# A two-layer graph convolution on one core: sums stored by relation, later loads, layer 2's bias added by VectorE, loops written out, and transposes of the identity at the ends of the layers

## The chip, the cores and the metric

The kernel runs on one core of a Trainium2 chip. The metric is the device time of one execution in microseconds (us), the median of several. In the rows, PE is TensorE (PEld its weight loads), DVE is VectorE, ACT is ScalarE, POOL is GpSimd and SP is SyncE. A name with a q behind it (SPq, DVEq) is the engine's queue or sequencer.

## What is computed

There are 3125 nodes with 128 features in fp32, and 50,000 edges, sorted by destination. Each edge has a source, a destination, one of 4 relations and a weight.

```python
h = jnp.maximum(_layernorm(x, axis=-1), 0.0)
ew = (edge_weight - edge_weight.min()) / (edge_weight.max() - edge_weight.min() + 1e-08)

def _rgcn_conv(x, src, dst, edge_type, edge_weight, W, root, bias):
    xj = x[src]
    m = 0
    for r in range(4):
        m = m + (edge_type == r)[:, None] * (xj @ W[r])
    m = m * edge_weight[:, None]
    return segment_sum(m, dst, num_segments=3125) + x @ root + bias

h = relu(_rgcn_conv(h, src, dst, edge_type, ew, W1, root1, b1))
h = _rgcn_conv(h, src, dst, edge_type, ew, W2, root2, b2)
out = x + h
```

## The kernel before, in words

The order of the sums is turned round: for each node and relation the rows of the sources are summed first, with their weights, and these sums are multiplied by `W[r]` afterwards.

**Tiles, groups, laps.** The edges are cut into tiles of 128. Four tiles are a group, four groups (slots 0 to 3) are a lap, and a layer has 24 laps (0 to 23) and then groups 96 and 97, the last of them with three tiles. Two tiles share a window of 24 neighbouring destination nodes, with 4 relations each: 96 columns.

**Rows of the sources.** For most tiles POOL fetches the 128 source rows by an indirect DMA (`gather_tile`, L329) into the group's slot, after ACT has copied the indices there (`place_index`, L406). One tile of each of the slots 1 to 3 comes by matmul instead, in layer 1 from lap 2 on and in layer 2 from lap 0 on: ACT takes the three columns of sources (`place_cols`, L415), PE spreads them over all partitions (`spread_sources`, L907), DVE compares them with the node numbers in six pieces (`build_piece`, L627), PE multiplies these one-hots with the rows of all nodes, split in two parts (`gather_piece`, L892), and DVE joins the parts (`join_parts`, L638). Groups 0 to 3 of layer 1 are fetched from x itself, since they don't need the stored rows of the layer norm (L324, 16 gathers).

**Sums.** ACT builds for each tile a matrix of weights, 128 edges x 96 columns (`build_select`, L421 and L428). PE multiplies the fetched rows with it (`sum_window`, L857), and DVE adds a window's result to `sums` (`add_window`, L608). In `sums` the four relations of a node lie beside each other.

**Blocks.** When 128 nodes are done, PE transposes their rows (`turn_rows`, L921), multiplies them with the root matrix (L927), after a matmul of one row for the bias (L925), and adds the product of the block's sums with the four `W[r]` (`relations`, L947; the sums are the weights that PE loads, with a step of 4 columns). In layer 1 ACT applies the ReLU (`new_block`, L451), SP stores the block and refills its sums with zeros from a tile (`store`, L301 and L304), and the parts for layer 2 are made (L455, L646). In layer 2 DVE adds x (`result_block`, L652) and SP stores it. The last two blocks of a layer use banks of their own.

**What sets the order.** It is written out by hand, for each engine apart; engines wait for each other by semaphores. PE's code has no loops there, while DVE (laps 3 to 22), ACT (laps 2 to 23) and POOL (from the first lap with matmuls) run theirs in a hardware loop. A slot's gathers wait until ACT has placed the indices, and this waits until PE has summed what the slot held. Layer 2's gathers wait until all blocks of layer 1 are stored. At the end of each layer a flag says whether the edges were as regular as the windows suppose (`if_irregular`, L235); with these inputs they are, and the other way is never taken. Each engine reads the flag.

**The start.** SP loads x and the constants, ACT issues the loads of the edge tables. `sums` is cleared in four parts, by POOL, DVE, ACT and a DMA (L284, L319, L461, L715). The layer norm goes in five chunks from DVE to ACT and back. Once at the end of lap 1 of layer 1, DVE tests the regularity (`edge_regularity`, L587 to L594).

## Time and profile before

| | |
|---|---|
| median of 3 runs | 852.15 us (852.0 to 854.39) |
| the profiled execution | 852.26 us |
| its span in the trace | 850.3 us |
| PE busy | 794.6 us, 93% of the span |
| DVE, ACT, POOL busy | 662.5, 594.9, 612.2 us |

The span is shorter than the time by 1.96 us, which lie around the program's instructions. Busy time is when an engine works on an instruction; waits for semaphores and the sequencer's work between two instructions are not in it. The chain of waits is followed back from the last instruction, at each step to what released it.

### The profile page before, as it was taken

To read this page: it belongs to the slowest core of one execution; us is meant where nothing else is said; L and a number is where in the kernel's file an instruction comes from. 1 tells how busy PE (TensorE), PEld (TensorE's weight loads), DVE (VectorE), ACT (ScalarE), POOL (GpSimd) and SP (SyncE) were. 2 spreads that over 40 slices of the span, in tenths; PEclk is the share of its full clock that TensorE was granted. 3 is DMA by queue.
4 is the path that set the end of the run, shared out by engine and by line. 5 is a ranking of instruction groups with operands and counts; after the bars stand their busy time and mean duration, and the time that the engine had idled before them with its cause. 6 is when DMAs were issued, how large, how long until landed. Compare 5 with 4: busy or idle time off the path is not lost.

```text
span 850.3 us, 21304 instructions
## 1 busy us (share of the span) xinstructions
PE 794.6 (93%) x5945; PEld 764.4 (90%) x5945; DVE 662.5 (78%) x998; ACT 594.9 (70%) x1923; POOL 612.2 (72%) x651
## 2 busy tenths in 40 slices
PE   0568999999999999999978999999999999999997
PEld 0468999999999999999978999999999999999997
DVE  7657788788778878887748887888788778878872
ACT  7776777777777777777667776776677677666762
POOL 7676777777777777777727777777777777777773
PEclk9999999999999999999989999999999999999999
DMA  8322222222222222222212222222222222222221
GB/s 309 105 53 62 76 69 69 81 69 69 67 82 69 68 82 70 68 67 84 69 52 54 54 60 56 57 59 56 56 57 59 56 57 59 56 57 56 59 57 37
DMA packets 36877, 59.68 MB, mean 70 GB/s; under 512 B 11812, under 2 KB 22288, under 8 KB 36688
## 3 DMA queue, kind: packets, MB, share of 16 engines
q0 software_dynamic: 20608, 42.25, 19.1%
q1 hardware_dynamic: 15632, 15.81, 5.4%
q8 instruction: 51, 0.84, 0.4%
q10 hardware_dynamic: 576, 0.70, 0.3%
q14 instruction: 10, 0.08, 0.0%
HBM read 45.95 MB, written 4.84 MB: 60 GB/s over the span
## 4 chain that ended last, share of the span: by engine, by line
PE 73%; DVE 12%; issue 5%; DVEq 3%; POOL 2%; ACT 2%; DMA 1%; ACTq 0%; POOLq 0%
PE gather_ps L892 24%; PE window_ps L857 15%; PE edge_ps L892 14%; DVE source_onehot L627 10%; PE block_ps L947 10%; PE other_block_ps L907 5%; PE block_ps L927 2%; PE block_ps L925 2%; POOL h_rows L324 2%; DVEq L598 1%; DVE sums L608 1%; DVEq L608 1%; ACT select L428 1%; DVE gathered L638 1%; ACT select L421 1%
## 5 line engine op out<-in xcount | busy, mean ns | idle before, releaser
L329 POOL DMA_INDIRECT gathered<-rows,slot_index x628 | 593.8, 945 | 220.2 <-issue 198.9
L627 DVE TENSOR_TENSOR source_onehot<-other_block_ps,constants_sb 128x1664 fp32r<-128x1664 f32 (+1 forms) x276 | 497.6, 1818 | 36.2 <-PE other_block_ps L907 30.4
L428 ACT ACTIVATE select<-select,weight,minus_weight 128x96 f32<-128x96 f32 x766 | 295.5, 456 | 38.6 <-ACT select L421 36.6
L892 PE MATMUL gather_ps<-parts,source_onehot 128*128 128x256 f32 x2300 | 309.7, 288 | 0.3 <-DVE source_onehot L627 0.3
L892 PEld LDWEIGHTS gather_ps<-parts,source_onehot 128*128 128x128 f32 x2300 | 284.8, 191 | 0.5 <-DVE source_onehot L627 0.5
L421 ACT ACTIVATE select<-constants_sb,key 128x96 f32<-128x96 f32 x766 | 225.0, 364 | 0.0
L857 PE MATMUL window_ps<-select,gathered 128*128 128x96 f32 x1532 | 199.9, 274 | 4.7 <-ACT select L428 2.7
L857 PEld LDWEIGHTS window_ps<-select,gathered 128*128 128x128 f32 x1532 | 189.9, 194 | 6.0 <-issue 4.8
L608 DVE TENSOR_TENSOR sums<-sums,window_ps 128x96 f32 x392 | 98.5, 251 | 102.9 <-PE window_ps L857 70.4
L892 PE MATMUL edge_ps<-parts,source_onehot 128*128 128x256 f32 x1150 | 162.2, 293 | 6.8 <-DVE parts L646 3.5
L892 PEld LDWEIGHTS edge_ps<-parts,source_onehot 128*128 128x128 f32 x1150 | 145.6, 194 | 15.6 <-DVE source_onehot L627 11.9
L406 ACT COPY slot_index<-src_sb 128x4 int32 (+1 forms) x192 | 36.6, 193 | 113.8 <-PE window_ps L857 113.4
L947 PE MATMUL block_ps<-W_sb,sums 128*128 128x128 f32 x368 | 93.2, 396 | 0.0
L947 PEld LDWEIGHTS block_ps<-W_sb,sums 128*128 128x128 f32 x368 | 89.4, 327 | 0.0
L638 DVE TENSOR_REDUCE gathered<-gather_ps 128x128 f32<-128x256 f32 x92 | 38.7, 420 | 32.3 <-PE gather_ps L892 31.4
L907 PE MATMUL other_block_ps<-constants_sb,source_cols 128*128 128x128 f32 x276 | 43.6, 297 | 11.7 <-DVE source_onehot L627 5.9
L907 PEld LDWEIGHTS other_block_ps<-constants_sb,source_cols 128*128 128x128 f32 x276 | 35.9, 197 | 17.8 <-issue 12.2
L415 ACT CAST source_cols<-src_sb 128x3 f32 (+1 forms) x46 | 8.9, 194 | 37.2 <-PE block_ps L947 32.6
L451 ACT ACTIVATE h_rows<-block_ps 128x128 f32 (+1 forms) x23 | 6.4, 278 | 30.8 <-PE block_ps L947 30.8
L927 PE MATMUL block_ps<-root_sb,block_cols 128*128 128x128 f32 x92 | 22.5, 326 | 0.0
L925 PE MATMUL block_ps<-b_sb,ones 1*128 1x128 f32 x92 | 22.2, 321 | 0.0
L857 PE MATMUL window_ps<-select,h_rows 128*128 128x96 f32 x32 | 7.7, 428 | 13.0 <-ACT h_rows L401 10.6
(85 smaller groups left out, 212.1 us busy)
## 6 DMA issues: line engine op xcount, KB each, us to landing
gathered<-rows,slot_index POOLq DMA_INDIRECT x628, 2.5
sums<-zeros SPq DMA_DIRECT2D x24, 256.0 KB, 2.9
x_sb<-x_blocks SPq DMA_DIRECT2D x5, 320.0 KB, 8.2
sums<-sums SPq DMA_DIRECT2D x1, 1600.0 KB, 12.5
rows<-h_rows SPq DMA_DIRECT2D x5, 320.0 KB, 6.4
rows<-h_rows SPq DMA_DIRECT2D x24, 64.0 KB
out_rows<-h_rows SPq DMA_DIRECT2D x24, 64.0 KB
W_sb<-W SPq DMA_DIRECT2D x2, 256.0 KB
```

The lines of the kernel that those rows point to most:

```text
L329: nc.gpsimd.indirect_dma_start(out=gathered[:, s, k, :], out_offset=None, in_=rows[l], in_offset=bass.IndirectOffsetOnAxis(ap=slot_index[: ...
L421: last = nc.scalar.activation(select[:, s, k, :], numbers[:, 0:COLS], ACT.Abs, bias=key[:, ds(g * GROUP + k, 1)], scale=-1.0)
L428: last = nc.scalar.activation(select[:, s, k, :], select[:, s, k, :], ACT.Relu, bias=weight[:, ds(g * GROUP + k, 1)], scale=minus_weight[: ...
L608: nc.vector.tensor_tensor(sums[:, ds(cols[j], COLS)], sums[:, ds(cols[j], COLS)], window_ps[s % 2][:, j * COLS:(j + 1) * COLS], ALU.add).t ...
L627: nc.vector.tensor_tensor(source_onehot[:, blocks, :], sources_ps[:, None, k * P:(k + 1) * P].to_broadcast([P, count, P]), node_id[:, bloc ...
L638: nc.vector.tensor_reduce(out=gathered[:, s, GROUP - 1, :], in_=gather_ps[MATMUL_SLOTS.index(s)][:, 0:PARTS * F].rearrange("p (q f) -> p f ...
L857: return nc.tensor.matmul(window_ps[s % 2][:, j * COLS:(j + 1) * COLS], gathered[:, s, k, :] if rows_of is None else rows_of, select[:, s, ...
L892: last = nc.tensor.matmul(gather_ps[q // len(HALVES)][:, 0:PARTS * F], source_onehot[:, b, :], parts[l][:, b, :, :].rearrange("p q f -> p ...
L907: last = nc.tensor.matmul(sources_ps[:, k * P:(k + 1) * P], source_cols[:, k:k + 1].to_broadcast([P, P]), identity[:, :], start=True, stop ...
L925: nc.tensor.matmul(product[:, 0:F], ones[0:1, :], b_sb[l][:, :], start=True, stop=False)
L927: nc.tensor.matmul(product[:, 0:F], block_cols[:, :], root_sb[l][:, :], start=False, stop=False).then_inc(fin["rooted"], 1)
L947: last = nc.tensor.matmul(product[:, 0:F], block_sums[:, r, :], W_sb[l][:, r * F:(r + 1) * F], start=False, stop=(r == R - 1))
```

## The change

- `sums` is laid out by relation: all nodes of relation 0, then of relation 1, and so on (`sums_of`). The window's columns, the key of an edge, the window adds (now four runs of 24 columns), the refill with zeros (four runs of 128) and the weights of the relation matmuls (now at step 1) follow from it.
- SP issues the loads of the edge tables, behind x and the constants; W, root and bias are loaded after the rows of the layer norm are stored. The DMA that cleared a part of `sums` goes; DVE clears these 3100 columns after the first selects.
- DVE's order of chunks, and ACT's, at the start: the next chunk's square root stands ahead of the last row of a chunk; the source columns of lap 2 are placed at the start.
- Layer 2's bias is added by DVE to all of x_sb, at the end of lap 1 of layer 1, and PE's bias matmul of layer 2 goes.
- The sources are spread by transposes, not by plain matmuls.
- The loops of POOL, ACT and DVE are written out. POOL's second test of the flag between the layers goes.
- PE transposes the identity into unused columns of block_ps, 24 times in the last lap of each layer, and 24 and 12 times ahead of and behind the spread at the start of layer 2 (`fill_in`).

```diff
+FILL = 24
+        sums_of = sums[:, :].rearrange("p (r n) -> p r n", r=R)
+        idle_ps = block_ps[:, F:2 * F]
-        CLEAR_BY_DVE = CLEAR_BY_POOL + 3800
-        CLEAR_BY_ACT = CLEAR_BY_DVE + 2600
+        CLEAR_BY_DVE = CLEAR_BY_POOL + 3300
+        CLEAR_BY_ACT = CLEAR_BY_DVE + 3200
 SP:
-            sp.wait_ge(sums_by_pool, 1)
-            sp.dma_start(sums[:, CLEAR_BY_ACT:], sums[:, 0:NODES * R - CLEAR_BY_ACT]).then_inc(sums_by_dma, 16)
+            sp.dma_start(dst_sb[:, :], dst).then_inc(edges_loaded, 16)
+            sp.dma_start(type_sb[:, :], edge_type).then_inc(edges_loaded, 16)
+            sp.dma_start(base_sb[:, :], window_base).then_inc(edges_loaded, 16)
+            for c in range(CHUNKS):
+                sp.wait_ge(rows_by_act, c + 1)
+                sp.dma_start(chunk_of(rows[0], c), ...).then_inc(rows_stored, 16)
             for l, (w, root, b) in enumerate(((W1, root1, b1), (W2, root2, b2))):
...
-                        sp.dma_start(sums[:, ds(b * BCOLS, BCOLS)], zeros[:, :]).then_inc(fin["sums_released"], 16)
+                        sp.dma_start(sums_of[:, :, ds(b * P, P)], zeros[:, :].rearrange("p (r n) -> p r n", r=R)
+                                     ).then_inc(fin["sums_released"], 16)
 POOL:
                     pool.wait_ge(regular_finish[0]["stored"], 16 * BLOCKS)
-                    with if_irregular(pool):
-                        pool.wait_ge(again_finish[0]["stored"], 16 * BLOCKS)
-                with pool.Fori(MATMUL_FROM[l], LAPS) as lap:
+                for lap in range(MATMUL_FROM[l], LAPS):
 ACT:
+            place_cols(0, MATMUL_FROM[0])
             chunk_std(0)
...
-                with act.Fori(2, LAPS) as lap:
+                for lap in range(2, LAPS):
-                    place_cols(l, lap)
+                    if lap > MATMUL_FROM[0] or l == 1:
+                        place_cols(l, lap)
 DVE:
-                nc.vector.tensor_tensor(sums[:, ds(cols[j], COLS)], sums[:, ds(cols[j], COLS)],
-                                        window_ps[s % 2][:, j * COLS:(j + 1) * COLS],
-                                        ALU.add).then_inc(window_added[l], 1)
+                its_sums = sums_of[:, :, ds(cols[j], NODES_IN_WINDOW)]
+                nc.vector.tensor_tensor(its_sums, its_sums, window_ps[s % 2][:, j * COLS:(j + 1) * COLS]
+                                        .rearrange("p (r n) -> p r n", r=R), ALU.add).then_inc(window_added[l], 1)
...
+            nc.vector.memset(sums[:, CLEAR_BY_ACT:], 0.0).then_inc(sums_cleared, 1)
+            dve.wait_ge(sums_cleared, 4)
...
                     if l == 0 and is_static(lap) and lap == 1:
                         edge_regularity()
+                        dve.wait_ge(params_loaded, 96)
+                        own = x_sb[:, :].rearrange("p (b f) -> p b f", f=F)
+                        nc.vector.tensor_tensor(own, own, b_sb[1][:, None, :].to_broadcast([P, BLOCKS, F]), ALU.add
+                                                ).then_inc(x_biased, 1)
+                        dve.wait_ge(x_biased, 1)
-                with dve.Fori(3, LAPS - 1) as lap:
+                for lap in range(LAPS):
                     lap_of_groups(lap)
 PE:
-                    last = nc.tensor.matmul(sources_ps[:, k * P:(k + 1) * P],
-                                            source_cols[:, k:k + 1].to_broadcast([P, P]), identity[:, :],
-                                            start=True, stop=True)
+                    last = nc.tensor.transpose(sources_ps[:, k * P:(k + 1) * P],
+                                               source_cols[:, k:k + 1].to_broadcast([P, P]), identity[:, :])
...
-                nc.tensor.matmul(product[:, 0:F], ones[0:1, :], b_sb[l][:, :], start=True, stop=False)
+                if l == 0:
+                    nc.tensor.matmul(product[:, 0:F], ones[0:1, :], b_sb[l][0:1, :], start=True, stop=False)
...
-                    last = nc.tensor.matmul(product[:, 0:F], block_sums[:, r, :], W_sb[l][:, r * F:(r + 1) * F],
+                    last = nc.tensor.matmul(product[:, 0:F], sums_of[:, r, b * P:(b + 1) * P], W_sb[l][:, r * F:(r + 1) * F],
                                             start=False, stop=(r == R - 1))
...
+            def fill_in(count):
+                for _ in range(count):
+                    nc.tensor.transpose(idle_ps, identity[:, :], identity[:, :])
...
+                    if last:
+                        staged(l, fin, b - 1)
+                        fill_in(FILL)
                     piece(lap + 1, 0)
...
                 if matmul_lap(l, 0):
+                    if l == 1:
+                        staged(0, regular_finish[0], LAST - 2)
+                        fill_in(FILL)
                     spread_sources(l, 0)
+                    if l == 1:
+                        fill_in(FILL // 2)
```

Three places where the order moves, each as it was before (lines of the kernel before) and as it is now (lines of the changed kernel). First ACT at the start, up to its first select; L406 and L411 copy indices into a slot, L415 and L420 take the source columns. Before:

```order
L460 ACT_TABLE_LOAD
L460 ACTIVATE rstd<-eps 128x1
L461 ACTIVATE sums<-sums 128x2600
L406 COPY slot_index<-src_sb 128x4 x4
L380 ACTIVATE rstd<-moments,eps 128x5 x2
L386 ACTIVATE h_rows<-x_sb,shift,rstd 128x128 x5
L380 ACTIVATE rstd<-moments,eps 128x5
```

And now:

```order
L465 ACT_TABLE_LOAD
L465 ACTIVATE rstd<-eps 128x1
L466 ACTIVATE sums<-sums 128x3200
L411 COPY slot_index<-src_sb 128x4 x4
L420 CAST source_cols<-src_sb 128x3
L380 ACTIVATE rstd<-moments,eps 128x5
L389 ACTIVATE h_rows<-x_sb,shift,rstd 128x128 x4
L380 ACTIVATE rstd<-moments,eps 128x5
```

The source columns of lap 2, which stood behind all selects of lap 1, now stand ahead of the layer norm; and ACT clears 600 columns more.

Second DVE at the end of lap 1 of layer 1, from the last window add of the lap to the first join of lap 2. Before:

```order
L608 TENSOR_TENSOR sums<-sums,window_ps 128x96
L587 TENSOR_SCALAR inside<-key 128x392
L588 SCALAR_TENSOR_TENSOR inside<-key,inside 128x392
L591 TENSOR_TENSOR regular<-dst_sb,constants_sb 128x392
L592 TENSOR_TENSOR regular<-regular,inside 128x392
L593 TENSOR_REDUCE least_regular<-regular 128x1
L594 TENSOR_SCALAR irregular<-least_regular 128x1
L598 TENSOR_LOAD first_nodes
L598 ISA x2
L638 TENSOR_REDUCE gathered<-edge_ps 128x128
```

And now:

```order
L614 TENSOR_TENSOR sums<-sums,window_ps 128x4x24
L589 SCALAR_TENSOR_TENSOR column<-dst_sb,type_sb 128x392
L591 TENSOR_SCALAR regular<-inside 128x392
L592 SCALAR_TENSOR_TENSOR inside<-inside,regular 128x392
L596 TENSOR_TENSOR regular<-dst_sb,constants_sb 128x392
L597 TENSOR_TENSOR regular<-regular,inside 128x392
L598 TENSOR_REDUCE least_regular<-regular 128x1
L599 TENSOR_SCALAR irregular<-least_regular 128x1
L811 TENSOR_TENSOR x_sb<-x_sb,b_sb 128x3200
L603 TENSOR_LOAD first_nodes
L603 ISA x2
L643 TENSOR_REDUCE gathered<-edge_ps 128x128
```

One operation (L589) and the add of the bias to x_sb (L811) are now between the last window add and the join.

Third PE in the last lap of layer 1, from the transposes of the last blocks to the last relation matmuls. L857 and L858 are window sums, L947 and L948 relation matmuls. Before:

```order
L933 MATMUL other_block_ps<-constants_sb,h_rows 128x128 x2
L857 MATMUL window_ps<-select,gathered 128x96 x8
L925 MATMUL block_ps<-b_sb,ones 128x128
L927 MATMUL block_ps<-root_sb,block_cols 128x128
L947 MATMUL block_ps<-W_sb,sums 128x128 x4
```

And now:

```order
L934 MATMUL other_block_ps<-constants_sb,h_rows 128x128 x2
L858 MATMUL window_ps<-select,gathered 128x96 x4
L960 MATMUL block_ps<-constants_sb 128x128 x24
L858 MATMUL window_ps<-select,gathered 128x96 x4
L926 MATMUL block_ps<-b_sb,ones 128x128
L928 MATMUL block_ps<-root_sb,block_cols 128x128
L948 MATMUL block_ps<-W_sb,sums 128x128 x4
```

The 24 transposes stand between the sums of the last lap's slots 2 and 3.

## Rows read from the trace of the kernel before

**Rows 1.** The page: busy time with share and instructions; the chain of waits by engine.

```profile
PE 794.6 (93%) x5945; PEld 764.4 (90%) x5945; DVE 662.5 (78%) x998; ACT 594.9 (70%) x1923; POOL 612.2 (72%) x651
...
PE 73%; DVE 12%; issue 5%; DVEq 3%; POOL 2%; ACT 2%; DMA 1%; ACTq 0%; POOLq 0%
```

**Rows 2.** L329's POOL instructions: stretch, length, busy (x); and its landing (page).

```profile
440.00:794.00 354.00, 267.46 (x285) 1.00 0.22 57
...
gathered<-rows,slot_index POOLq DMA_INDIRECT x628, 2.5
```

**Rows 3.** Timeline, POOL: start us, us, what, [idle before, what ended it].

```profile
85.74 0.94 POOL L329 DMA_INDIRECT gathered<-rows,slot_index  x1 [2.10 <-ACT slot_index L406]
...
424.31 0.94 POOL L329 DMA_INDIRECT gathered<-rows,slot_index  x1 [0.31 <-issue]
439.08 0.94 POOL L329 DMA_INDIRECT gathered<-rows,slot_index  x1 [13.83 <-issue]
...
793.66 0.94 POOL L329 DMA_INDIRECT gathered<-rows,slot_index  x1 [0.30 <-issue]
...
837.25 0.94 POOL L329 DMA_INDIRECT gathered<-rows,slot_index  x1 [0.30 <-issue]
```

**Rows 4.** Chain of waits in order of time, layer 2: start us, us, what.

```profile
595.03 0.88 PE window_ps L857 x8
...
599.94 0.91 PE other_block_ps L907 x6
...
608.97 0.41 PE block_ps L925 x2
609.39 0.42 PE block_ps L927 x2
609.80 1.86 PE block_ps L947 x8
611.67 0.88 PE window_ps L857 x8
```

**Rows 5.** Timeline, DVE, one lap of layer 2.

```profile
596.32 0.25 DVE L608 TENSOR_TENSOR sums<-sums,window_ps 128x96 f32 x1 [0.98 <-PE window_ps L857]
```

**Rows 6.** Groups of instructions: xcount | busy us, mean ns | idle before.

```profile
L947 PEld LDWEIGHTS block_ps<-W_sb,sums 128*128 128x128 f32 x368 | 89.4, 327 | 0.0
...
L927 PEld LDWEIGHTS block_ps<-root_sb,block_cols 128*128 128x128 f32 x92 | 13.7, 188 | 5.6
...
L638 DVE TENSOR_REDUCE gathered<-edge_ps 128x128 f32<-128x256 f32 x46 | 19.3, 419 | 0.6 <-issue 0.6
...
L921 PE MATMUL turned_ps<-constants_sb,h_rows 128*128 128x128 f32 x46 | 12.6, 274 | 0.0
```

**Rows 7.** Timeline of all engines in the start.

```profile
1.61 3.23 DVE L715 MEMSET sums<- 128x3800 f32 x1 [1.46 <-PEq L1080]
...
35.65 0.82 DVE L646 TENSOR_TENSOR parts<-h_rows,parts 128x640 fp32r<-128x640 f32 x1
...
36.11 1.18 POOL L329 DMA_INDIRECT gathered<-rows,slot_index  x1 [0.30 <-issue]
...
40.92 2.02 PE L857 MATMUL window_ps<-select,gathered 128*128 128x96 f32 x8 [0.68 <-ACT select L428]
...
46.45 1.65 PE L907 MATMUL other_block_ps<-constants_sb,source_cols 128*128 128x128 f32 x6 [3.52 <-ACT source_cols L415]
```

**Rows 8.** Chain in order of time, layer 1, end of lap 1 and start of lap 2.

```profile
64.12 0.58 DVE regular L591
...
66.66 0.44 DVE gathered L638
```

**Rows 9.** Timeline of all engines at the ends of both layers.

```profile
433.55 0.28 ACT L451 ACTIVATE h_rows<-turned_ps 128x128 f32<-128x128 f32 x1 [1.18 <-PE turned_ps L947]
...
846.72 0.31 SPq L306 DMA_DIRECT2D out_rows<-h_rows  x1
```

**Rows 10.** Stretch: PE, PEld, DVE, ACT, POOL busy, then the granted clock.

```profile
420.00:440.00 20.00, 16.03 (x92) 14.69 (x91) 6.86 (x15) 9.74 (x35) 4.95 (x6) 0.88 0.18 53
```

106 lines of the change are left out of this document (47 added, 59 removed).

## The prediction

> **What bounds the kernel now.** Read first the page's shares and its chain of waits [rows 1]. PE is busy for 93% of the span and carries 73% of the chain, POOL is busy for 72% and carries 2%, so the first reading is that PE is the bound and that all PE time saved is saved. The second view, the gathers of POOL alone, says otherwise. A gather is busy for 0.94 us, but the next one starts 1.25 us after it, with 0.30 us between them for which nothing is waited. From 439.08 to 793.66 there are 285 gathers [rows 2, 3], so 284 steps in 354.58 us, 1.2485 us each, without one wait that shows. A lap of four groups has 16 tiles, and 3 of them come by matmul, so POOL needs 13 x 1.2485 = 16.23 us for a lap. The third view, the chain in order of time, gives PE's lap: the same matmuls return every 16.64 us in layer 2 (595.03 to 611.67) [rows 4]. In layer 1 a lap takes 16.55 us, worked out below from POOL. The two engines are 0.3 to 0.4 us apart in a lap: PE is the bound in the middle, and POOL stands right behind it.
>
> Over a whole layer POOL is nearer still. Layer 1 has 16 + 286 + 7 = 309 gathers from the stored rows, layer 2 has 312 + 7 = 319. From the first of layer 2 (439.08) to the last (837.25) are 398.17 us for 318 steps, and 318 x 1.2485 = 397.0: only 1.2 us of waits. In layer 1, from 85.74 to 424.31 are 266 steps in 338.57 us, against 332.1 at POOL's own pace [rows 2, 3], so 6.5 us of waits (338.57 / 266 x 13 is the lap of 16.55 us), and the gather of 85.74 itself came after one of 2.10 us for ACT's slot index.
>
> The fourth view, DVE's instructions of one lap, shows how far DVE is from the bound: it waits 0.98 us for PE at the head of a lap [rows 5], and it waits for the spread of the sources, which gets shorter.
>
> **What the change takes from PE.** (a) Sums by relation: the weights of the eight relation matmuls of a block (four, in two passes each) are read at step 1 instead of step 4. They take 1.86 us, 0.233 each, against 0.87 us for eight window matmuls, 0.11 each [rows 4]; the weight load lasts 327 ns, and 188 ns for the root matmul, which has the same shape and step 1 [rows 6]. I take 0.112 each, the near row: 8 x 0.121 = 0.97 us a lap. The other bound is nothing, if the step isn't the cause. (b) The sources are spread by transposes. The trace has one record for each transpose of fp32 (46 for 46 blocks [rows 6]) and two for each matmul, so three of six records of 0.11 us go: 0.33 us a lap; bounds 0 and 0.45 (half of 0.91 [rows 4]). (c) Layer 2 has no bias matmul on one row: 0.41 us, and the root matmul behind it, 0.42 us for two records, falls to 0.22 [rows 4]: 0.61 us a lap; bounds 0.41 and 0.61.
>
> PE's lap falls to 16.55 - 1.30 = 15.25 us in layer 1 and 16.64 - 1.91 = 14.7 us in layer 2. DVE's falls to 16.64 - 0.98 - 0.33 = 15.3 us, and about 0.2 more in layer 1, where it also splits a block. The loops that are written out take off some of the address arithmetic and the branch of POOL, ACT and DVE; I cost this at nothing, since the 0.30 us ahead of a gather are there too at 36.11, in a lap that never stood in a loop [rows 7]. So POOL is what is late next, at 16.23 us a lap, and the larger part of 1.3 to 1.9 us a lap is not to be had.
>
> **The sum,** against the span of 850.3 us, read along POOL.
>
> Start, up to the gather at 85.74. ACT now places the source columns of lap 2 at the very start. Before, PE's spread at 46.45 waited 3.52 us for them; now it can follow the window matmuls that end at 42.94 [rows 7]. Against this DVE gets the last 3100 columns of sums to clear, just before its first window add: the one of 3800 columns took 3.23 us [rows 7], so 2.65 us, which lies mostly beside ACT's selects. I take 3.4 us earlier for what follows. Then, at the end of lap 1, DVE has one operation more of 0.58 us in the regularity test [rows 8], and the bias added to all of x_sb: 3200 columns, where 640 took 0.82 us [rows 7]. At that pace less the fixed part it is 3.5 us; bounds 1.8 and 4.1. Behind it wait the join of lap 2, which stood at 66.66, and PE's next group. So the join comes at 66.66 - 3.4 + 0.58 + 3.5 = 67.3, 0.7 us later. After it the spread is shorter by 0.8 us (half of the 1.65 us that it takes at half clock [rows 7]) and the relations by 0.97, so the gather of 85.74 comes 1.1 us earlier. Bounds: 4 earlier, 4 later. The five loads and stores that move on SP's and ACT's queues and the transfer of zeros that goes may let the first gather start earlier, but the slots of laps 2 and 3 come free by PE and DVE, and that sets the rest.
>
> Layer 1 from there: 6.5 us of waits go, less 0.5 for what stays: 6.0.
>
> Between the layers: 14.77 us from the last gather to the next (424.31 to 439.08 [rows 3]). After the last gather g its rows land at g + 2.5 [rows 2], the last six window matmuls end at g + 3.5, two adds with 0.2 between them at g + 4.4, the eight relation matmuls (now 0.9 us, and the block before them is long done, since PE no longer lags) at g + 5.8. From the last ReLU of layer 1 (433.55), which the relations release at once, to POOL's start (439.08) are 5.5 us [rows 3, 9]: the ReLU, the store and its landing, and POOL's second test of the flag, which goes. The test is bounded by 0 and by what the same way takes without it: 3.6 us at the end of the kernel, where a store is issued at 846.72 and the span ends at 850.3 [rows 9]. With the ReLU and the issue (0.6) that is 4.2 to 5.5 us. I take 4.5: the next gather at g + 5.8 + 4.5 = g + 10.3. Gain 4.5; bounds 2 and 6. The transposes of the identity lie beside this: 24 x 0.11 = 2.7 us ahead of the spread and 1.3 us behind it, while DVE builds. They may delay the first one-hots by a microsecond or two, but PE needs the joined rows only when the first four gathers have landed, 3 x 1.25 + 2.5 = 6.3 us after POOL's start, so 16 us after g.
>
> Layer 2: of 1.2 us of waits 0.9 go.
>
> End: 850.3 - 837.25 = 13.05 us. Again g + 5.8 for the relations, then DVE's add (0.3 us) and the store; from its issue at 846.72 to the end are 3.6 us [rows 9]. g + 9.75: gain 3.3; bounds 1.5 and 3.7.
>
> Sum: 1.1 + 6.0 + 4.5 + 0.9 + 3.3 = 15.8 us. Span 834.5; the profiled execution took 852.26 us, 1.96 more than its span, and the median of the runs is 852.15, so the two agree. Forecast: **836.5 us**.
>
> [...] In the early laps a gather that ran beside DVE's split (both inputs in SBUF) took 1.18 us instead of 0.94 [rows 3, 7]. [...]
>
> [...] At the change of layers the granted clock falls to 0.88 in the slice from 420 to 440 [rows 10], in which PE is busy for 16.03 of 20 us. The Trainium skill, "TensorE: Matmul & The Clock Gate", section on PE-mode transpose, says that transposes don't count as activity that raises the clock.
>
> **Rivals.**
> - Half clock at the ends. If PE, now ahead, idles between its last groups and the transposes hold nothing, the last window and relation matmuls run at 1.2 GHz: eight window matmuls of the start, at half clock, took 2.02 us [rows 7], against 0.88 in the chain of a full lap [rows 4]. That is 0.7 + 0.9 us at each layer's end: span + 3.2, 839.7 us. For it: PE gets gaps of about 1 us there that it didn't have. Against it: 20 us with PE busy for 16.03 still had 0.88 of the clock, so it takes longer pauses than these [rows 10].
> - PE's whole saving counts, if POOL's 0.30 us between gathers can shrink: laps of 15.5 and 15.3 us, limited by DVE, so 20 x 1.1 + 24 x 1.3 = 53 us, and 9 us at start and ends: about 790 us. Against it stand 284 equal steps.
> - The start goes wrong: bias add and clearing are not covered, POOL is 4 us later than now at 85.74: 841.6 us.
> - Slower: each window add of DVE writes four runs of 24 columns instead of one of 96. It decides from the point where DVE's lap passes PE's present one: (16.6 - 15.3) / 8 adds = 0.16 us more on the 0.25 us of an add [rows 5]. At twice the price the lap is 17.3 us, 46 laps x 0.7 = 32 us more, less some 9 us at start and ends: 875 us. Against it: the join reads 256 columns at a step of 128 in 0.42 us, 1 ns a column like the plain add [rows 6].
> - The relation weights stay at 0.233 (the step wasn't the cause): PE's laps are 16.25 and 15.7, POOL is still the bound, and 16 relation matmuls at each layer's end cost up to 1.9 us more than I took: 840.4 us.
>
> **Chances.** The forecast 0.60 (its own range 832 to 841), half clock at the ends 0.14, late start 0.09, weights unchanged 0.04, the whole saving 0.03, slower window adds 0.06, and 0.04 for gains that cancel to no change. The range that should hold the time 8 times in 10 is 830 to 845. Within 0.3% (2.6 us) of the time before is no change that can be told: 0.04. Slower 0.06, faster 0.90.
>
> **What would show it.** Steps of 1.25 us between gathers through both layers with no wait for the slot index after lap 4; relation matmuls at 0.11 us each; PE idle for 1 to 1.5 us in each lap, ended by gathered rows; the window adds still near 0.25 us; 10 us from the last gather of layer 1 to the first of layer 2. Wrong if POOL still waits for ACT's slot index each lap, if a gather's step isn't 1.25, or if PE or DVE has no idle time in a lap.

## The result and the profile after

The changed kernel takes 840.7 us (median of four runs, 839.85 to 841.36), against 853.15 us for the kernel before in the same comparison: ratio 0.9853, 95% interval 0.9833 to 0.9874. It is faster, by 12.5 us or 1.5%. The forecast was 836.5 us with a range of 830 to 845: sign and range held, and the time is 4.2 us above the forecast. The profiled execution took 841.12 us, its span is 839.0 us, 11.3 us less than before, where the sum had 15.8.

First the page of the changed kernel: busy time with share and instructions, and the chain of waits by engine.

```profile
PE 726.4 (87%) x5841; PEld 697.1 (83%) x5841; DVE 670.3 (80%) x999; ACT 589.9 (70%) x1923; POOL 614.9 (73%) x651
...
POOL 49%; issue 31%; PE 10%; DVE 6%; DMA 3%; DVEq 1%; POOLq 0%; ACT 0%
```

PE is busy for 68 us less and the kernel is 11 us faster. The chain that went over PE for 73% [rows 1] now goes over POOL and the 0.30 us ahead of each gather ("issue"), although POOL's busy share has only gone from 72 to 73%. Below are the gathers of the same stretch of layer 2 as in [rows 2] (stretch, length, POOL's busy time with its count, granted clock, DMA share, GB/s).

```profile
440.00:794.00 354.00, 267.46 (x285) 1.00 0.22 58
```

There are 285 gathers in 354 us, the count and the busy time of before. No gather was won in this stretch. POOL was as full before the change as behind it.

The next rows are POOL's timeline (start us, us, what, idle time before it and what ended it): the start, the last gather of layer 1 with the first of layer 2, and the last of all.

```profile
66.62 3.11 POOL L332 DMA_INDIRECT gathered<-rows,slot_index  x1 [0.30 <-issue]
...
73.21 0.94 POOL L332 DMA_INDIRECT gathered<-rows,slot_index  x1 [2.24 <-ACT slot_index L411]
...
86.97 0.94 POOL L332 DMA_INDIRECT gathered<-rows,slot_index  x1 [0.70 <-issue]
...
419.15 0.94 POOL L332 DMA_INDIRECT gathered<-rows,slot_index  x1 [0.30 <-issue]
430.49 0.94 POOL L332 DMA_INDIRECT gathered<-rows,slot_index  x1 [10.39 <-DMA rows<-h_rows]
...
827.47 0.94 POOL L332 DMA_INDIRECT gathered<-rows,slot_index  x1 [0.30 <-issue]
```

With [rows 3] they give the terms of the sum one by one. A positive gain is time saved. POOL's gathers are counted from 0, the 16 from x first, so gather 58, which stood at 85.74 before, is the first of lap 4.

| term | before, us | after, us | gain forecast | gain measured |
|---|---|---|---|---|
| start, up to gather 58 | 85.74 | 86.97 | 1.1 | -1.2 |
| layer 1 from there (266 steps) | 338.57 | 332.18 | 6.0 | 6.4 |
| last gather of layer 1 to first of layer 2 | 14.77 | 11.34 | 4.5 | 3.4 |
| layer 2 (318 steps) | 398.17 | 396.98 | 0.9 | 1.2 |
| last gather to the end | 13.05 | 11.53 | 3.3 | 1.5 |

The two layers came out as worked out, 7.6 us against 6.9. The start and the two ends are 5.2 us short.

The groups of instructions (xcount, busy us, mean ns, idle before and what ended most of it) show the parts of PE's saving.

```profile
L948 PEld LDWEIGHTS block_ps<-W_sb,sums 128*128 128x128 f32 x368 | 44.8, 192 | 0.0
L908 PE MATMUL other_block_ps<-constants_sb,source_cols 128*128 128x128 f32 x138 | 23.8, 282 | 4.3 <-DVE source_onehot L632 4.1
L858 PE MATMUL window_ps<-select,gathered 128*128 128x96 f32 x1532 | 208.9, 280 | 61.6 <-DMA gathered<-rows,slot_index 45.2
L614 DVE TENSOR_TENSOR sums<-sums,window_ps 128x96 f32 x392 | 98.3, 251 | 88.2 <-PE window_ps L858 54.0
```

The weight loads of the relation matmuls last 192 ns instead of 327 [rows 6]. The spreads have 138 records for 46 laps, three a lap. A window add still lasts 0.25 us. What PE was given, it waits away: its window matmuls waited 45.2 us for gathered rows, about 1 us a lap.

The start, on DVE (start us, us, what, idle before):

```profile
28.58 0.87 DVE L698 BATCH_NORM_STATS2 raw_stats<-h_rows 128x6 f32<-128x128 f32 x4 [3.08 <-DMA h_rows<-x_rows,src_sb]
...
34.27 2.64 DVE L744 MEMSET sums<- 128x3100 f32 x1 [0.59 <-issue]
38.02 0.26 DVE L614 TENSOR_TENSOR sums<-sums,window_ps 128x96 f32 x1 [1.11 <-issue]
...
65.43 3.48 DVE L811 TENSOR_TENSOR x_sb<-x_sb,b_sb 128x3200 f32<-128x3200 f32 x1
69.65 0.42 DVE L643 TENSOR_REDUCE gathered<-edge_ps 128x128 f32<-128x256 f32 x1 [0.74 <-DVE x_sb L811]
```

And the end, on PE, DVE and SP, behind the last gather at 827.47:

```profile
828.77 0.74 PE L858 MATMUL window_ps<-select,gathered 128*128 128x96 f32 x2 [0.65 <-DMA gathered<-rows,slot_index]
...
830.92 0.74 PE L858 MATMUL window_ps<-select,gathered 128*128 128x96 f32 x2 [1.41 <-DMA gathered<-rows,slot_index]
...
831.46 1.97 PE L948 MATMUL other_block_ps<-W_sb,sums 128*128 128x128 f32 x8
...
833.22 1.83 PE L948 MATMUL turned_ps<-W_sb,sums 128*128 128x128 f32 x8
...
835.08 0.29 DVE L657 TENSOR_TENSOR h_rows<-turned_ps,x_sb 128x128 f32<-128x128 f32 x1 [1.33 <-PE turned_ps L948]
835.40 0.31 SPq L309 DMA_DIRECT2D out_rows<-h_rows  x1
```

Each group of eight relation matmuls takes over 1.8 us here, where the eight at 415.09, at a granted clock of 1.00, took 1.06. The granted clock from 831.46 to 835.00 was 0.52, so these ran at 1.2 GHz for nearly all of it.

Between the layers, the last ReLU on ACT, 6.7 us behind the last gather at 419.15:

```profile
425.83 0.28 ACT L456 ACTIVATE h_rows<-turned_ps 128x128 f32<-128x128 f32 x1 [0.60 <-PE turned_ps L948]
```

### The profile page after: what moved, and what is told of

It is laid out like the page before. It is cut to its first block, busy times and chain, and to the rows that moved or that the text cites. A ratio compares the mean times of both kernels' runs of the same rounds, so it can differ in the third digit from the quotient of the medians.

```text
span 839.0 us, 17907 instructions
## 1 busy us (share of the span) xinstructions
PE 726.4 (87%) x5841; PEld 697.1 (83%) x5841; DVE 670.3 (80%) x999; ACT 589.9 (70%) x1923; POOL 614.9 (73%) x651
## 4 chain that ended last, share of the span: by engine, by line
POOL 49%; issue 31%; PE 10%; DVE 6%; DMA 3%; DVEq 1%; POOLq 0%; ACT 0%
POOL gathered L332 47%; DVE source_onehot L632 3%; PE window_ps L858 3%; PE gather_ps L893 3%; PE edge_ps L893 2%; POOL h_rows L327 2%; DMA gathered<-rows,slot_index 2%; DVEq L603 1%; DVE sums L614 1%; DMA h_rows<-x_rows,src_sb 1%; PE other_block_ps L908 1%; PE block_ps L948 0%; PE other_block_ps L948 0%; DVE x_sb L811 0%; DMA src_sb<-src 0%
## 5 line engine op out<-in xcount | busy, mean ns | idle before, releaser
L858 PE MATMUL window_ps<-select,gathered 128*128 128x96 f32 x1532 | 208.9, 280 | 61.6 <-DMA gathered<-rows,slot_index 45.2
L858 PEld LDWEIGHTS window_ps<-select,gathered 128*128 128x128 f32 x1532 | 189.4, 194 | 78.3 <-issue 41.9
L411 ACT COPY slot_index<-src_sb 128x4 int32<-128x4 int32 x192 | 36.5, 193 | 176.3 <-PE window_ps L858 175.4
L893 PE MATMUL edge_ps<-parts,source_onehot 128*128 128x256 f32 x1150 | 151.6, 287 | 6.3 <-DVE parts L651 4.3
L948 PE MATMUL block_ps<-W_sb,sums 128*128 128x128 f32 x368 | 48.6, 275 | 0.0
L948 PEld LDWEIGHTS block_ps<-W_sb,sums 128*128 128x128 f32 x368 | 44.8, 192 | 0.0
L908 PE MATMUL other_block_ps<-constants_sb,source_cols 128*128 128x128 f32 x138 | 23.8, 282 | 4.3 <-DVE source_onehot L632 4.1
L858 PE MATMUL window_ps<-select,h_rows 128*128 128x96 f32 x32 | 7.7, 430 | 17.1 <-DVE select L717 11.1
L858 PEld LDWEIGHTS window_ps<-select,h_rows 128*128 128x128 f32 x32 | 7.1, 329 | 17.6 <-DVE select L717 11.5
L908 PEld LDWEIGHTS other_block_ps<-constants_sb,source_cols 128*128 128x128 f32 x138 | 15.3, 143 | 6.2 <-issue 5.6
L643 DVE TENSOR_REDUCE gathered<-edge_ps 128x128 f32<-128x256 f32 x46 | 19.1, 416 | 0.7 <-DVE x_sb L811 0.7
L327 POOL DMA_INDIRECT h_rows<-x_rows,src_sb x16 | 15.6, 974 | 5.0 <-issue 4.3
```

What stands on the lines that cost most here:

```text
L327: nc.gpsimd.indirect_dma_start(out=raw_tile(t), out_offset=None, in_=x_rows, in_offset=bass.IndirectOffsetOnAxis(ap=src_sb[:, t:t + 1], ax ...
L411: nc.scalar.copy(slot_index[:, s, :], src_sb[:, ds(g * GROUP, GROUP)]).then_inc(slot_indexed[l], 1)
L643: nc.vector.tensor_reduce(out=gathered[:, s, GROUP - 1, :], in_=gather_ps[MATMUL_SLOTS.index(s)][:, 0:PARTS * F].rearrange("p (q f) -> p f ...
L858: return nc.tensor.matmul(window_ps[s % 2][:, j * COLS:(j + 1) * COLS], gathered[:, s, k, :] if rows_of is None else rows_of, select[:, s, ...
L893: last = nc.tensor.matmul(gather_ps[q // len(HALVES)][:, 0:PARTS * F], source_onehot[:, b, :], parts[l][:, b, :, :].rearrange("p q f -> p ...
L908: last = nc.tensor.transpose(sources_ps[:, k * P:(k + 1) * P], source_cols[:, k:k + 1].to_broadcast([P, P]), identity[:, :])
```

## The experiments

The theory at the start of the study: POOL's gathers, one every 1.25 us, pace both layers before and after the change, so that PE's savings beyond about 0.3 us a lap are lost. The rival: PE is the bound, and its savings add up. The missing 4.5 us were then looked for in the start and at the ends. In four kernels that ran beside each other (one gather less, the layout alone, the bias in pieces, no transposes) a gather step was 0.2% longer than in most others (1.251 us against 1.2485), which is 1.6 us over the program. So kernels that did not run beside each other are compared by their ratio to the kernel before, or by the distances between instructions.

### Is POOL the pace?

**One gather less.** Slot 0 gathers three tiles of four in the laps that have gathers by matmul. This leaves out the fetch of 46 tiles; the matmuls sum the rows that stood there before.

```diff
-                for k in range(GROUP - by_matmul(l, lap, s)):
+                for k in range(GROUP - (by_matmul(l, lap, s) or (s == 0 and matmul_lap(l, lap)))):
```

> The changed kernel with 12 instead of 13 gathers in each lap that has gathers by matmul: slot 0 gathers three tiles of four, and the window matmuls sum the rows that the fourth held before, so that all other engines do the same work. Theory (POOL's gathers bound both layers): POOL's lap falls from 16.23 to 14.98 us, DVE and PE are then the bound at 15.2 to 15.5 us, 46 laps x 0.7 to 1.0 = 32 to 46 us less, 795 to 809 us. Rival (something else paces the laps, and the gathers only follow): at most 5 us less, 836 to 841 us.

Measured: 793.25 us, ratio 0.9288 (0.9254 to 0.9322), 47 us below the changed kernel. Its page and its gathers in layer 2:

```profile
PE 713.4 (90%) x5841; PEld 689.9 (87%) x5841; DVE 663.0 (84%) x999; ACT 589.2 (75%) x1923; POOL 571.2 (72%) x605
...
PE 35%; DVE 32%; issue 21%; DVEq 8%; POOL 2%; DMA 1%; ACT 0%
```
```profile
440.00:760.00 320.00, 241.31 (x257) 1.00 0.23 58
```

257 gathers in 320 us are still one every 1.25 us, so a lap of 12 takes 15.0 us. The theory holds, and the time is even 2 us below what was expected: in layer 2 PE and DVE can do a lap in 15.0 us, not 15.2 to 15.5. Note the chain. It gives POOL 2%, as it did before the change, while POOL has no pause in the gathers of this stretch. Where three engines are within tenths of a microsecond a lap, the chain runs over whichever came last by a little.

**One part of the change alone.** The kernel before, with nothing changed but the layout of the sums:

```diff
+        sums_of = sums[:, :].rearrange("p (r n) -> p r n", r=R)
...
-                block_sums = sums[:, b * BCOLS:(b + 1) * BCOLS].rearrange("p (n r) -> p r n", r=R)
...
-                    last = nc.tensor.matmul(product[:, 0:F], block_sums[:, r, :], W_sb[l][:, r * F:(r + 1) * F],
+                    last = nc.tensor.matmul(product[:, 0:F], sums_of[:, r, b * P:(b + 1) * P], W_sb[l][:, r * F:(r + 1) * F],
```

> The kernel before with the sums laid out by relation alone, so that the relation matmuls read their weights at step 1; loops, loads, bias matmuls and spreads as before. Theory (PE's lap falls by 0.97 us to 15.6, below POOL's 16.23, and all that can be had in a lap is had by this part alone): layer 1 gains 6 us, layer 2 1 us, the 16 relation matmuls at each layer's end 1 to 2 us each, 842 to 845 us. Rival (PE is the bound and its savings count in full): 46 laps x 0.97 = 45 us less, 807 us. Second rival (the step is not what makes the weight load slow): 852 us, relation matmuls still at 0.233 us.

Measured: 842.76 us, ratio 0.9868 (0.9838 to 0.9898). Its relation weights in the groups, and its gathers of layer 2:

```profile
L949 PEld LDWEIGHTS block_ps<-W_sb,sums 128*128 128x128 f32 x368 | 46.5, 198 | 0.0
```
```profile
440.00:794.00 354.00, 267.79 (x283) 1.00 0.22 57
```

It gains 1.3% where the whole change gains 1.5%. The bias matmuls, the spreads by matmul and the loops are all still there, and its gathers keep their pace all the same (1.251 us a step, as in the three kernels that ran beside it). The loops therefore cost the gathers nothing, as assumed.

**All but that part.** The changed kernel with the sums in their old order:

```diff
-        sums_of = sums[:, :].rearrange("p (r n) -> p r n", r=R)
+        sums_of = sums[:, :].rearrange("p (n r) -> p r n", r=R)
```

> The changed kernel with the sums in their old order (four relations of a node side by side), all other parts as changed: relation matmuls read their weights at step 4 again, DVE's window adds write at a step of 16 bytes. Theory (PE's lap rises by 0.97 us to about 16.1 in layer 1 and 15.6 in layer 2, still under POOL's 16.23): the laps keep their pace, only the ends lose, 843 to 845 us. Rival (PE has become the bound of the changed kernel, and its parts add up): 46 laps x 0.5 to 0.97 = 23 to 45 us more, 863 us or above.

Measured: 845.07 us, ratio 0.9900 (0.9879 to 0.9921). From its groups and its gathers:

```profile
L947 PEld LDWEIGHTS block_ps<-W_sb,sums 128*128 128x128 f32 x368 | 89.4, 327 | 0.0
...
L613 DVE TENSOR_TENSOR sums<-sums,window_ps 128x96 f32 x392 | 129.1, 329 | 80.8 <-PE window_ps L857 45.2
```
```profile
440.00:794.00 354.00, 267.46 (x285) 1.00 0.20 57
```

PE is slower by a microsecond a lap, and DVE's 392 window adds by 0.08 us each, and the laps keep POOL's pace. What is lost lies in the start (gather 58 at 89.17) and at the ends (12.6 us between the layers, 12.2 at the end). So the layout alone gives 1.3%, everything else alone 1.0%, and both together 1.5%, not 2.3%. Whichever part comes first takes the 0.4 us a lap that lie between PE and POOL. The 1.0% has one cost in it that neither the kernel before nor the changed one has, the window adds of 329 ns (four runs of 24 columns with a step of 4, where the kernel before adds 96 columns side by side).

### Where the start went

**The bias in pieces,** one block of 128 columns in each lap of layer 1 from lap 2:

```diff
-                        nc.vector.tensor_tensor(own, own, b_sb[1][:, None, :].to_broadcast([P, BLOCKS, F]), ALU.add
-                                                ).then_inc(x_biased, 1)
-                        dve.wait_ge(x_biased, 1)
+                    if l == 0 and lap > 1:
+                        for b in range(lap - 2, BLOCKS if lap == LAPS - 1 else lap - 1):
+                            own = x_sb[:, b * F:(b + 1) * F]
+                            nc.vector.tensor_tensor(own, own, b_sb[1][:, :], ALU.add).then_inc(x_biased, 1)
```

> The changed kernel with the bias added to x_sb a block at a time, one block of 128 columns in each lap of layer 1 from lap 2, instead of 3200 columns in one operation at the end of lap 1. Theory (that operation made the start late, once by holding DVE for 3.48 us ahead of the join of lap 2, once by holding a gather of POOL that lasts 3.1 us beside it instead of 0.94): the join comes 3.4 us earlier, no gather of the start lasts over 1.6 us, the gather that stands at 86.97 comes at 83.5 to 84.5, 838 us. Rival (the start is set by ACT's selects and slot indices and by PE at half clock): the gather comes less than 1 us earlier, 840 to 841 us.

Measured: 839.43 us, ratio 0.9829 (0.9805 to 0.9854). DVE's join of lap 2, and three of POOL's gathers:

```profile
65.79 0.42 DVE L643 TENSOR_REDUCE gathered<-edge_ps 128x128 f32<-128x256 f32 x1 [0.57 <-issue]
```
```profile
66.26 0.95 POOL L332 DMA_INDIRECT gathered<-rows,slot_index  x1 [0.30 <-issue]
...
75.01 0.95 POOL L332 DMA_INDIRECT gathered<-rows,slot_index  x1 [1.54 <-ACT slot_index L411]
...
82.96 0.94 POOL L332 DMA_INDIRECT gathered<-rows,slot_index  x1 [0.69 <-issue]
```

The join stands at 65.79 instead of 69.65, the gather of 66.26 lasts 0.95 us instead of 3.11, and gather 58 comes 4.0 us earlier. The theory holds in the trace. In the medians the ratio differs from the changed kernel's by 0.0024, 2 us, which their intervals can't tell apart.

**The bias in pieces and the clearing early:** the last 3100 columns are cleared where DVE waits for raw tiles.

```diff
+            nc.vector.memset(sums[:, CLEAR_BY_ACT:], 0.0).then_inc(sums_cleared, 1)
             raw_tiles_moments(3)
...
             nc.vector.memset(zeros[:, :], 0.0).then_inc(zeros_ready, 1)
-            nc.vector.memset(sums[:, CLEAR_BY_ACT:], 0.0).then_inc(sums_cleared, 1)
```

> The changed kernel with the bias added a block at a time in layer 1, and the last 3100 columns of sums cleared while DVE waits for the last raw tiles (25.5 to 28.6), instead of ahead of its first window add. Against the run with the bias in pieces alone (first gather past lap 3 at 82.96): theory (ACT's selects, one after the other without a pause from 35.4 on, set the start and not DVE's adds) less than 1 us further, 838 to 839 us. Rival (the clearing pushed the whole start back by the 2.7 us that it takes): 2.5 us further, 836 us.

Measured: 835.71 us, ratio 0.9788 (0.9768 to 0.9808), 5 us below the changed kernel beside it (0.9848). DVE's clearing and its first window add, and POOL's gathers 32 and 58:

```profile
26.18 2.64 DVE L738 MEMSET sums<- 128x3100 f32 x1 [0.60 <-issue]
...
34.17 0.19 DVE L614 TENSOR_TENSOR sums<-sums,window_ps 128x96 f32 x1
```
```profile
47.95 0.94 POOL L332 DMA_INDIRECT gathered<-rows,slot_index  x1 [3.17 <-ACT slot_index L411]
...
81.44 0.94 POOL L332 DMA_INDIRECT gathered<-rows,slot_index  x1 [0.72 <-ACT slot_index L411]
```

The first window add comes 3.9 us earlier than at 38.02, and gather 58 by 1.5 us (82.96 to 81.44). That lies between theory (under 1) and rival (2.5): the clearing did push the start back, and ACT's selects held back most of what its move freed. PE now waits for them:

```profile
41.67 2.02 PE L860 MATMUL window_ps<-select,gathered 128*128 128x96 f32 x8 [0.68 <-ACT select L433]
```

**ACT's slot indices earlier:** those of the first two groups of lap 2 ahead of the selects of the group before.

```diff
+                        if s == SLOTS - 1:
+                            act.wait_ge(windows_summed[0], SLOTS + 1)
+                            place_index(0, 2 * SLOTS, 0)
                         act.wait_ge(windows_summed[0], s + 1)
                         renew_select(0, SLOTS + s, s)
```

> The kernel with the bias in pieces and the early clearing, and ACT places the slot indices of the first two groups of lap 2 one group earlier, ahead of the selects behind which they stood. Theory (POOL's last large wait of the start, 2.9 us ahead of the gather at 47.95, is for ACT's queue alone): that gather comes 2.5 us earlier and the ones behind it too, 833 us. Rival (the gathers of lap 2 wait for the slots by PE and DVE a moment later anyway): under 1 us less than 835.7.

Measured: 835.0 us, ratio 0.9795 (0.9776 to 0.9814), no different from 0.9788. POOL's gathers 32, 52 and 58:

```profile
45.03 0.94 POOL L332 DMA_INDIRECT gathered<-rows,slot_index  x1 [0.31 <-issue]
...
72.41 0.94 POOL L332 DMA_INDIRECT gathered<-rows,slot_index  x1 [1.54 <-ACT slot_index L411]
...
80.37 0.94 POOL L332 DMA_INDIRECT gathered<-rows,slot_index  x1 [0.71 <-issue]
```

Gather 32 comes 2.9 us earlier as expected, and gather 58 only 1.1 us: a new wait for a slot stands at 72.41. The rival was right on the time, and the theory's 833 us was missed.

### The clock at the ends

The changed kernel once more, to compare with:

> The changed kernel once more, as the measure for the three that run beside it: 840 to 842 us, or 0.985 of the kernel before.

Measured: 840.22 us, ratio 0.9848 (0.9829 to 0.9868).

**Without the transposes of the change** (`FILL = 0`):

> The changed kernel without its 24, 24 and 12 transposes of the identity. Theory (both layers run at the pace of POOL's gathers, 1.2485 us each, and the transposes stand where nothing on the path waits for PE): 841 us, within 1 us of the changed kernel; the spread of layer 2 comes 2.6 us earlier and nothing follows from it. Rival (the transposes hold the clock for what comes behind them): the last two groups of windows and the relations of each layer run at half clock from an earlier point, 1 to 2 us more for each layer, 843 to 845 us.

Measured: 843.67 us, ratio 0.9878 (0.9853 to 0.9903). The interval overlaps with the changed kernel's, so the medians don't tell the two apart; the traces show more. Stretches of 10 us around layer 1's last gather and its relations (length, then PE, PEld, DVE, ACT, POOL busy, granted clock): first without any transposes, then as changed, then with those of the next experiment too.

```profile
420.00:430.00 10.00, 6.98 (x36) 6.57 (x35) 1.78 (x6) 3.62 (x15) 0.95 (x1) 0.67 0.28 77
```
```profile
418.00:428.00 10.00, 5.71 (x30) 5.05 (x30) 1.78 (x6) 2.94 (x13) 1.79 (x2) 0.83 0.29 81
```
```profile
418.00:428.00 10.00, 7.13 (x63) 6.75 (x61) 1.78 (x6) 3.43 (x14) 1.77 (x2) 1.00 0.30 81
```

The first of these begins 0.3 us ahead of its last gather (420.30), the other two 1.1 us. Without transposes the clock is at 0.67, with those of the change at 0.83. What the 24 transposes do is seen best in the 13 us that end 1 us ahead of each layer's last gather: 0.85 and 0.86 without them, 1.00 in every kernel here that has them. Over the last groups themselves they don't always hold it: the kernels with the bias in pieces and with the early clearing have the same transposes and stand at 0.67 and 0.66 in the stretch shown above, laid around their own last gather. The change puts its transposes 8 us ahead of that gather (410.77), and the pauses that matter come behind them. Without transposes the way from the last gather to the next is 11.75 us instead of 11.34, and the end 11.9 instead of 11.5, so they bring some 0.8 us in the trace; against the kernel with the bias in pieces, which ran beside this one (11.38 and 11.7), it is 0.5. The theory (they do nothing) was wrong by that much, and the rival (1 to 2 us a layer) too large, though the time lies in its range.

**Transposes in the pauses,** 18 ahead of the last full group, 2, 6 and 9 (15 in layer 2) ahead of the last three tiles:

```diff
+            def end_fill(count):
+                for _ in range(count):
+                    nc.tensor.transpose(gather_ps[2][:, 0:P], identity[:, :], identity[:, :])
...
+                end_fill(18)
                 sum_group(l, GROUPS - 2, 0, LAPS)
...
                 for k in range(LAST_TILES):
+                    end_fill(((2, 6, 9), (2, 6, 15))[l][k])
                     pe.wait_ge(last_gathered[l][k], 16)
```

> The changed kernel with further transposes of the identity, put where PE waits for the last gathers of each layer: 18 ahead of the last full group, 2, 6 and 9 (15 in layer 2) ahead of the three tiles of the last group, into a bank of the gathers by matmul that is free by then. Theory (PE's pauses between the last groups bring the clock down, and transposes fill them): full clock up to the last relation matmul, which comes 1.5 us earlier after the last gather in layer 1 and 1.8 us earlier in layer 2, 3 us less in all. Rival (transposes don't hold the clock): as the changed kernel within 0.5 us. Second rival (the last tile's landing and the store set the ends, whatever the clock): under 1 us less.

Measured: 839.11 us, ratio 0.9827 (0.9807 to 0.9846). PE at its end, the last gather being at 827.06, and the granted clock of 826 to 836 (as changed: 0.66):

```profile
828.55 1.80 PE L965 MATMUL gather_ps<-constants_sb 128*128 128x128 f32 x15
830.19 0.36 PE L858 MATMUL window_ps<-select,gathered 128*128 128x96 f32 x2
830.38 1.08 PE L949 MATMUL other_block_ps<-W_sb,sums 128*128 128x128 f32 x8
831.48 1.16 PE L949 MATMUL turned_ps<-W_sb,sums 128*128 128x128 f32 x8
```
```profile
826.00:836.00 10.00, 6.52 (x53) 5.81 (x53) 1.80 (x7) 0.00 (x0) 1.70 (x2) 0.99 0.13 37
```

Transposes hold the clock: 0.99 instead of 0.66, and eight relation matmuls take 1.1 us instead of 1.8 to 2. The Trainium skill, "TensorE: Matmul & The Clock Gate", section on PE-mode transpose, says that they don't count as busy time for the clock in the same way; here the measurement decides against it. In the median this is 1.1 us less than the changed kernel beside it, where 3 were expected, and the two intervals overlap. In the traces it is clear: from the last gather to the next 10.8 us, against 11.3 to 11.4 in the five kernels with the change's transposes alone, and from the last of all to the end 10.3 us, against 11.4 to 11.7. In layer 1 the 18 were too many, as PE waited little ahead of that group, and the windows came 0.7 us late.

**The same as real matmuls,** half as many with two records each:

> As with the further transposes, but as fp32 matmuls of the identity with itself, two records each, in half the number (9; 1, 3 and 4, in layer 2 7), so that PE is busy for the same time. If any busy time holds the clock, both are alike, 3 us less than the changed kernel; if transposes don't count and matmuls do, only this one has full clock in the last relation matmuls; if neither has, the pauses are not what brings the clock down.

Measured: 839.56 us, ratio 0.9838 (0.9819 to 0.9857). From the last gather to the first of the next layer 10.88 us (10.81 with transposes), and to the end 10.33 us in both. The granted clock over the ten us from 1.1 us ahead of each layer's last gather is 1.00 in both kernels. A matmul and a transpose of the same length do the same here.

**All together,** with 3; 4, 6 and 6 transposes in layer 1:

> The same and the further transposes at the ends, fewer in layer 1 (3; 4, 6 and 6) than in the run before, where they held the windows up, 18; 2, 6 and 15 in layer 2. Theory: against the kernel without them 1.3 us less at the end of layer 1 and 1.1 to 1.8 us less at the end, 830 to 831 us. Rival: under 1 us in all.

Measured: 833.92 us, ratio 0.9774 (0.9758 to 0.9790). This beats the changed kernel by 0.75% and the kernel before by 2.3%. Beside the kernel without the further transposes (835.0 us) it is 1.1 us, with intervals that overlap, where 2.4 to 3.1 and a time of 830 to 831 were expected. In the traces the further transposes bring 1.1 us at each layer's end; of this some 1 us is lost again in gather steps of 1.2501 us instead of 1.2485. First POOL's last gather of layer 1 and first of layer 2, then the last store, issued by SP (the last gather of all is at 820.83, the span 831.1):

```profile
413.09 0.95 POOL L332 DMA_INDIRECT gathered<-rows,slot_index  x1 [0.30 <-issue]
423.30 0.95 POOL L332 DMA_INDIRECT gathered<-rows,slot_index  x1 [9.26 <-DMA rows<-h_rows]
```
```profile
826.75 0.31 SPq L309 DMA_DIRECT2D out_rows<-h_rows  x1
```

Between the layers it takes 10.21 us, where the prediction's sum had 10.3. At the end the last store is issued 5.92 us behind the last gather (7.93 as changed), so 2.0 us earlier, but the span ends only 1.2 us earlier. In the three kernels with further transposes or matmuls the span ends 10.3 us behind the last gather. The trace's records of semaphore instructions, which the views leave out, show what comes last. In the changed kernel SP has done its part 11.3 us behind the last gather, and POOL meets the other engines at the end of the program right behind it, at 11.35. In all three kernels with an earlier store SP is done at 9.3 to 9.5, and POOL meets the others only at 10.1. So the last store no longer sets the end, and POOL does. What POOL does in these 10.1 us after its last gather isn't recorded, and no run was made on it.

## Why the prediction was right or wrong

- **The bound** was right, and it is the part on which the rest stands: [rows 2] gave the pace of the gathers, and all kernels of this study keep it in layer 2. The rival that PE's whole saving counts (790 us) fell with the kernel that has the layout alone.
- **The two layers,** 6.0 and 0.9 us forecast, 6.4 and 1.2 measured. Relations, spreads and window adds had the prices taken from the nearest rows.
- **The start,** 1.1 us earlier forecast, 1.2 us later measured. Two steps failed.
  - "I take 3.4 us earlier for what follows." That counted the wait that went (3.52 us for ACT's source columns) and not what comes late next. PE's timeline after the change has a new idle time in its place, and the spread only 0.7 us earlier than at 46.45 [rows 7]:

```profile
38.83 3.70 PE L858 MATMUL window_ps<-select,h_rows 128*128 128x96 f32 x16 [5.95 <-issue]
...
45.74 0.80 PE L908 MATMUL other_block_ps<-constants_sb,source_cols 128*128 128x128 f32 x3
```

  PE's third group of windows needs the banks that DVE empties with its first window adds (38.02), and these stood behind the clearing that I let lie "mostly beside ACT's selects". With the clearing moved, the adds came at 34.17 and the spread at 43.49.
  - The bias add. Its length was right (3.48 us against 3.5). For the gather beside it the rows gave 0.24 us (1.18 against 0.94), and the sum has no term for it. The gather issued at 66.62 lasted 3.11 us, until 0.8 us past the end of DVE's operation. The Trainium skill ("SBUF — State Buffer", section on who interferes with whom) says that a DVE instruction with two SBUF inputs contends with a GpSimd instruction that reads SBUF, but also that its probe did not show `tensor_tensor` stalling a DMA; for this gather, which reads its indices from SBUF, the measurement decides against the second. Nor did a wait for a slot, like the 2.10 us of [rows 3], swallow it: the join had come late too, and POOL waited all the same (2.24 us at 73.21). With the add in pieces both were gone, and gather 58 came 4.0 us earlier.
- **Between the layers,** 4.5 us forecast, 3.4 measured. The relations were to end 5.8 us behind the last gather g; the ReLU that follows at once stands at g + 6.7 (425.83). From there to the next gather are 4.7 us, against 4.5 in the sum, so the number of that step held and the one before it failed. But the ReLU is not quite what the gather follows. In the kernels with the bias in pieces and with the early clearing it stood 0.4 us later, at g + 7.1, and the next gather came at g + 11.4 and 11.3 all the same. What stays the same in nine kernels, 5.42 to 5.51 us ahead of the next gather, is SP's store of the block before the last one (425.01 here), behind which SP issues the refill of its sums and the last store. The sum had no such term, so a part of its fit is luck; no run was made on it.
- **The end,** 3.3 us forecast, 1.5 measured. The last add stands at g + 7.6 instead of g + 5.8, with the last rows landed at g + 3.4 instead of g + 2.5 and 20 matmuls at 1.2 GHz for most of their time. From the add to the end are 3.9 us, as in the sum. Had the add come in time, this step would have failed: it is 4.7 us where the add stands at g + 5.6, since POOL then comes last.
- **What failed at both ends** is the clock. With it held, in the last experiment, the ReLU stands at g + 5.5 (418.60) and the last add at g + 5.6, 0.2 to 0.3 us ahead of the sum:

```profile
826.44 0.29 DVE L666 TENSOR_TENSOR h_rows<-turned_ps,x_sb 128x128 f32<-128x128 f32 x1 [0.88 <-PE turned_ps L960]
```

  That is 1.2 us earlier in layer 1 and 2.0 at the end, and in the time of the kernel 1.1 us and 1.2. Of the 2.0 us some 0.3 are not the matmuls' pace: the window of the last tile began at g + 3.1, where the changed kernel still waited for its rows. So the rival "half clock at the ends", with a chance of 0.14, came true in its mechanism, beside a mechanism of the laps that was right; its price was 3.2 us, and holding the clock gave back 2.3. The argument against it was an average: 20 us with PE busy for 16.03 and still 0.88 of the clock [rows 10]. In those 20 us the clock was 1.00 from 423 to 434, through the last relations, and fell behind them. The pauses that decide are those between the last few groups, with the matmuls of the last blocks right behind them.
- **Two errors that nearly cancel.** The sum had the last rows landed at g + 2.5, the median of all gathers [rows 2]. In layer 1 the last windows waited for them until g + 2.8. From there to the ReLU it is 2.7 us where the clock is held, and the sum had 3.3.
- **The slower window adds and the weights that stay at 0.233** both fell with the groups: 251 ns and 192 ns.

## What to carry to other kernels

Look for the engine whose steps are equal and without waits, by start-to-start distance, not for the one with the highest busy share or the largest part of the chain: POOL at 72% busy and 2% of the chain was full. When two engines are within a few tenths of a microsecond a lap, work saved on the first is worth only that difference, and the parts of a change don't add up. Here a long operation of DVE with both inputs in SBUF cost twice, once on DVE and once at the gather it held, so it goes in pieces into laps that have room. Where PE waits for its last inputs, something it can do in just that pause keeps the clock for what comes behind it; such work placed 8 us earlier brings less (0.5 to 0.8 us, against 2.3 us on top of it here).

## What the runs showed of the hardware

- A gather of 128 rows of 512 bytes costs 1.2485 us of POOL, 0.94 of it shown as busy, through 318 steps of layer 2 in a row (1.251 in four other kernels).
- The same gather lasted 3.11 us beside a DVE add of 3.48 us with both inputs in SBUF. Beside DVE's clearing of 3100 columns (2.64 us) none was longer than 0.95.
- The stationary operand at a step of 16 bytes loads in 327 ns, at step 1 in 192 to 198. A window add into sums at that step takes DVE 329 ns instead of 251.
- Transposes kept the granted clock as matmuls did: 0.99 to 1.00 at the ends in both, and the same 10.3 us from the last gather to the end. That was not expected.
- POOL met the other engines at the end of the program 10.1 us behind its last gather in three kernels in which SP was done 0.6 to 0.8 us earlier.
